# An attention kernel on one core: the setup work inside the first pairs is put in another order on all engines

**Profiler page.** The page is one execution under the profiler, slowest core; times in us unless marked ns, Lnnn a source line. Parts: engine busy times, 40 slices in busy tenths (PEclk is TensorE's granted clock), DMA queues, the critical chain, the costliest instruction groups (busy, mean ns, idle before and its releaser), DMA issues. The chain is left out here.

```text
span 1659.5 us, 31030 instructions
## 1 busy us (share of the span) xinstructions
PE 1615.3 (97%) x8198; PEld 811.3 (49%) x8198; DVE 1133.8 (68%) x2344; ACT 967.1 (58%) x1445; POOL 641.9 (39%) x635
## 2 busy tenths in 40 slices
PE   7778999999999999999999999999999999999998
PEld 4334444544544544554554554454454454455454
DVE  4667777667667667667666766766766766766664
ACT  4545665665665656656556556566566565665653
POOL 2242553434543433454433454443454343322120
PEclk9989999999999999999999999999999999999999
DMA  7445764465554564555545556446445455454543
GB/s 231 77 88 93 143 128 85 90 131 109 106 105 91 110 130 90 101 99 120 115 94 98 105 114 129 86 90 131 95 95 104 92 109 105 91 89 87 108 92 81
DMA packets 628258, 175.73 MB, mean 106 GB/s; under 512 B 604544, under 2 KB 627200, under 8 KB 628224
## 3 DMA queue, kind: packets, MB, share of 16 engines
q1 hardware_dynamic: 628224, 175.32, 52.8%
HBM read 16.91 MB, written 8.39 MB: 15 GB/s over the span
## 5 line engine op out<-in xcount | busy, mean ns | idle before, releaser
L437 PE MATMUL ps<-probs_t,x_nat 128*128 128x512 f16 x3072 | 714.7, 379 | 0.1
L387 PE MATMUL ps<-x_turn,q_t 128*128 (+1 forms) x2688 | 646.2, 380 | 11.3 <-DVE row_max L962 7.2
L717 ACT ACTIVATE wqk<-score,exp_bias,exp_scale 128x1024 f16<-128x1024 f32 x256 | 317.7, 1241 | 370.1 <-DVE exp_bias L990 363.8
L931 DVE TENSOR_TENSOR wqk<-score,wqk 128x1024 f16<-128x1024 f32 x256 | 319.6, 1248 | 293.9 <-ACT score L719 293.8
L437 PEld LDWEIGHTS ps<-probs_t,x_nat 128*128 (+1 forms) x3072 | 300.8, 98 | 349.9 <-issue 1.4
L387 PEld LDWEIGHTS ps<-x_turn,q_t 128*128 128x128 f16 x2688 | 261.6, 98 | 320.2 <-issue 12.0
L711 ACT ACTIVATE wqk<-ps 128x512 f32<-128x512 f32 x384 | 226.1, 589 | 274.5 <-PE ps L387 274.2
L1167 POOL TENSOR_TENSOR q_s<-q_s 128x256 f32<-128x256 f32 x63 | 50.1, 795 | 859.2 <-ACT q_s L698 859.1
L719 ACT ACTIVATE score<-score,exp_bias,exp_scale 128x1024 f32<-128x1024 f32 x256 | 315.4, 1232 | 0.0
L962 DVE CUSTOM_DVE_ANT_0 score<-wqk,ps,row_max 128x512 f32<-128x512 f32 x256 | 190.7, 745 | 49.1 <-PE ps L387 24.9
L962 DVE CUSTOM_DVE_ANT_0 score<-wqk,ps 128x512 f32<-128x512 f32 x256 | 175.3, 685 | 71.4 <-ACT wqk L711 31.0
(11 more groups left out here) (99 smaller groups left out, 735.9 us busy)
## 6 DMA issues: line engine op xcount, KB each, us to landing
probs_t<-wqk SPq DMA_TRANSPOSE x512, 3.2
x_res<-in_x_dram SPq DMA_DIRECT2D x7, 1024.0 KB, 5.6
out_dram<-x_res SPq DMA_DIRECT2D x7, 1024.0 KB, 4.6
wqk<-in_L_conv_W_qkv_dram SPq DMA_DIRECT2D x4, 512.0 KB, 7.5
wo<-in_x_dram SPq DMA_DIRECT2D x2, 1024.0 KB, 5.7
wv<-in_x_dram SPq DMA_DIRECT2D x2, 1024.0 KB, 6.0
x_res<-in_x_dram SPq DMA_DIRECT2D x2, 512.0 KB, 5.7
wv<-in_L_conv_W_qkv_dram SPq DMA_DIRECT2D x2, 512.0 KB, 5.1
```

Source lines behind the costliest of these rows:

```text
L387: mm = pe.matmul(ps[:, bank, :], q_t[:, half, l, left, u * P:(u + 1) * P], x_blocks(k, g, r, n, c), start=(begin and (l, r) == (0, 0)), st ...
L437: mm = pe.matmul(ps[:, Y_BANK + c, :], lhs, probs_t[:, half_of, r, j, :], start=(j == 0 and (l, r) == (0, 0)), stop=(j == JT - 1 and (l, r ...
L717: act.activation(probs_n[:, row, 0, :], score[:, row, :], ACT.Exp, bias=exp_bias[:, row:row + 1], scale=exp_scale[:, half:half + 1]).then_ ...
L931: dve.tensor_tensor(probs_n[:, row, 1, :], score[:, row, :], probs_n[:, row, 0, :], ALU.subtract).then_inc(probs_split, 1)
```

**Old kernel.**

| | before |
|---|---|
| median of 3 runs | 1661.91 us (1661.19 to 1662.98) |
| profiled execution, its own time | 1661.33 us |
| span in its trace | 1659.5 us |
| TensorE busy | 1615.3 us (97%) |
| VectorE / ScalarE / GpSimd busy | 1133.8 / 967.1 / 641.9 us |
| mean granted clock of TensorE | 0.993 |

**Reference program.**

```python
qkv = jnp.einsum('bnc,cd->bnd', xf, W_qkv).reshape(B, -1, h, 3 * C)   # xf: 8 images, 1024 rows, 256 channels; h = 4
q, k, v = jnp.split(qkv, 3, axis=-1)
atten = jnp.einsum('bihd,bjhd->bijh', q, k) * C ** (-0.5)
atten = softmax(atten, axis=2)
res = jnp.einsum('bijh,bjhd->bihd', atten, v).reshape(B, -1, h * C)
res = jnp.einsum('bnd,dc->bnc', res, W_out) + b_out
return (res + xf).reshape(B, H, W, C)
```

**Change tried.** Setup work of image 0's pairs changes places. On TensorE the turned columns of the scales, the queries of the next half and the products M are issued in other units or at other points of them, the first two query products go into banks 0 and 3, and some products into other banks. ScalarE and VectorE follow with their copies, splits, maxima and scale columns; VectorE takes the maxima after a unit's joins and not between them. The maxima of images 2 to 7 are spread over other units. GpSimd makes the sums of queries 3 ahead of image 1's first quarter, and `prepare(0)` and `prepare(1)` both fall into pair 1; SyncE turns quarter 0 in the middle of pair 1 and quarter 1 at its end, where before quarter 0 was turned at the end of pair 0. The loops over images 1 to 7 keep their order.

```diff
--- before.py
+++ after.py
@@ -19,6 +19,8 @@
...
+FIRST_BANKS = (0, 3)
 PREV_BANKS = (0, 1, 6, 7)
...
@@ -298,7 +300,10 @@
...
                 if prep and not early:
-                    turn_quarter(k, i, par)
+                    if first and k == 1:
+                        turn_quarter(0, 0, par)
+                    else:
+                        turn_quarter(k, i, par)
                 if early:
...
@@ -306,7 +311,7 @@
...
                 turn_unit(2 * k + 1, 1, 1, early)
-                if prep and early:
+                if first and k == 1:
                     turn_quarter(k, i, par)
...
@@ -399,7 +404,7 @@
...
                             "p a n q -> p (a n) q")
-                        mm = pe.matmul(ps[:, Q_BANK + c2, :].rearrange("p (n q) -> p n q", n=2), lhs, rhs,
+                        mm = pe.matmul(ps[:, bank, :].rearrange("p (n q) -> p n q", n=2), lhs, rhs,
                                        start=first, stop=(c == CT - 1 and (l, r) == (1, 0)))
...
@@ -451,11 +456,11 @@
...
             a_product(0, 0)
+            turn_column(0, 6)
+            turn_column(1, 7)
             pe.wait_ge(w_in[1], 16)
...
             turn_weights(2, 1, 1)
-            turn_column(0, 6)
-            turn_column(1, 7)
             pe.wait_ge(w_kept_act, 3)
...
@@ -466,14 +471,14 @@
...
             pe.wait_ge(x_first[0], 32)
-            pe.wait_ge(xt_split, 4)
-            q_bank(0, 0, 0)
-            q_bank(0, 0, 1)
+            q_bank(0, 0, 0, FIRST_BANKS[0])
+            pe.wait_ge(a_kept, 1)
+            q_bank(0, 0, 1, FIRST_BANKS[1])
             pe.wait_ge(w_kept_act, 5)
-            pe.wait_ge(a_kept, 1)
-            a_product(3, 2)
+            a_product(1, 2)
             pe.wait_ge(x_first[1], 32)
...
@@ -513,11 +518,11 @@
...
                 if first:
+                    pe.wait_ge(xt_split, 4)
                     pe.wait_ge(w_in[3], 16)
...
                     pe.wait_ge(wv_in, 16 * CT)
-                    pe.wait_ge(q_copied, 2)
                     turn_v(6, 0)
...
@@ -525,8 +530,20 @@
...
                 if not later and half and u == 0:
-                    pe.wait_ge(wv_kept, HEADS)
-                    m_product(5, 2)
+                    pe.wait_ge(m_kept, 1)
+                    pe.wait_ge(ao_scale_ready, 1)
+                    pe.wait_ge(a_split, 2)
+                    q_bank(1, 0, 0, Q_BANK)
+                    q_bank(1, 0, 1, Q_BANK + 1)
+                if first_image and k == 1 and not half and u == 0:
+                    pe.wait_ge(q_copied, 6)
+                    turn_column(3, Q_BANK)
+                    turn_column(4, Q_BANK + 1)
+                if first_image and k == HEADS - 1 and half and u == 1:
+                    pe.wait_ge(q_copied, 2 * (f + 1) + 2)
+                    turn_column(5, Q_BANK + 1)
...
@@ -534,6 +551,8 @@
...
                     pe.wait_ge(summed, 4 * (n - 1) + SUM["12"])
+                if first:
+                    pe.wait_ge(a_kept, 2)
                 score_product(k, half, u, "5", B_BANK, S1, (1, 0, 0), True)
...
@@ -545,9 +564,6 @@
...
                     pe.wait_ge(q_copied, 2 * (2 * PAIRS) if last and half else 2 * (f + 1) + 2)
-                    if first_image and k == HEADS - 1 and half:
-                        turn_column(5, Q_BANK + 1)
                     out_bank(k - 1, 0)
...
@@ -558,28 +574,26 @@
...
                     pe.wait_ge(q_copied, 4)
+                    turn_column(2, Q_BANK + 1)
                     m_product(6, 0)
...
-                    pe.wait_ge(ao_scale_ready, 1)
-                    m_product(4, 3)
+                    m_product(4, 2)
...
                 score_product(k, half, u, "7", U_BANK, S3, (1, 1, 0), False)
-                if first:
-                    pe.wait_ge(a_kept, 2)
-                else:
+                if not first:
                     pe.wait_ge(summed, 4 * (n - 1) + SUM["21"])
...
-                if u == 0 and not (last and half):
+                if not later and half and u == 0:
+                    pe.wait_ge(m_kept, 2)
+                    m_product(5, 3)
+                elif u == 0 and not (last and half):
...
                         pe.wait_ge(wv_kept, 2)
-                    if not later and half:
-                        pe.wait_ge(m_kept, 2)
                     if first_image and half and k < HEADS - 1:
...
@@ -588,8 +602,8 @@
...
                         pe.wait_ge(x_landed, 32 * (k - 1))
-                    q_bank(k + half, 1 - half, 0)
-                    q_bank(k + half, 1 - half, 1)
+                    q_bank(k + half, 1 - half, 0, Q_BANK)
+                    q_bank(k + half, 1 - half, 1, Q_BANK + 1)
                 if u == 1 and (later or half):
...
@@ -597,12 +611,7 @@
...
                 if not later and not half and u == 1:
-                    m_product(7, 1)
-                    turn_column(2, 4)
-                if not later and half and u == 1:
-                    pe.wait_ge(q_copied, 6)
-                    turn_column(3, Q_BANK)
-                    turn_column(4, Q_BANK + 1)
+                    m_product(5, 1)
...
@@ -734,13 +743,13 @@
...
             keep(5, 2, 2, 1)
-            q_copy(0, 0)
-            q_copy(0, 1)
+            q_copy(0, 0, FIRST_BANKS[0])
+            q_copy(0, 1, FIRST_BANKS[1])
...
                            q_s[:, 1:4, :].rearrange("p b q -> p (b q)"), ACT.Copy).then_inc(q0_high, 1)
-            keep_a(2, 3)
+            keep_a(2, 1)
             act.wait_ge(q0_summed, 4)
...
@@ -757,38 +766,43 @@
...
                     keep_v(1, 7)
-                else:
-                    exps(n - 1, 1 - half if u == 0 else half, 1 - u, 1)
                 if not later and not half and u == 1:
...
                 if not later and half and u == 0:
-                    a_part(1)
-                    keep_m(1, 7)
-                    keep_m(2, 5)
+                    keep_m(1, 5)
+                if not first:
+                    exps(n - 1, 1 - half if u == 0 else half, 1 - u, 1)
                 copy(m, "u2", "6", 1, "12")
...
                 if not later and half and u == 0:
-                    keep_m(3, 4)
+                    q_copy(f + 1, 0, Q_BANK)
+                    q_copy(f + 1, 1, Q_BANK + 1)
+                    keep_m(2, 4)
                 if u == 0 and later:
...
                     y_part(f - 2, 1)
+                if not later and not half and u == 1:
+                    a_part(1)
+                if not later and half and u == 0:
+                    keep_m(3, 5)
                 exps(n, half, u, 0)
-                if u == 0 and not (last and half):
-                    q_copy(f + 1, 0)
-                    q_copy(f + 1, 1)
+                if u == 0 and not (last and half) and (later or not half):
+                    q_copy(f + 1, 0, Q_BANK)
+                    q_copy(f + 1, 1, Q_BANK + 1)
                 if not later and half and u == 1:
                     a_part(2)
-                    a_part(3)
                 if first_image and k == 1:
...
                     m_part(2 * half + u)
+                    if not half and u == 1:
+                        a_part(3)
...
@@ -897,21 +911,24 @@
...
             def first_queries():
-                a21, a11, a22, a12, s1, s2, s3, s4 = (q_s[:, i, :] for i in range(8))
-                dve.wait_ge(q_copied, 2)
-                dve.tensor_tensor(s1, a21, a22, ALU.add).then_inc(q0_summed, 1)
-                dve.tensor_tensor(s3, a11, a21, ALU.subtract).then_inc(q0_summed, 1)
-                dve.wait_ge(q0_summed, 1)
-                dve.tensor_tensor(s2, s1, a11, ALU.subtract).then_inc(q0_summed, 1)
-                dve.wait_ge(q0_summed, 3)
-                dve.tensor_tensor(s4, a12, s2, ALU.subtract).then_inc(q0_summed, 1)
-                for i, (first, end, done) in enumerate(((0, 3, q0_split), (3, 7, q_split))):
+                def low(i, first, end, done):
                     dve.wait_ge(q0_high, i + 1)
...
+                a21, a11, a22, a12, s1, s2, s3, s4 = (q_s[:, i, :] for i in range(8))
+                dve.wait_ge(q_copied, 2)
+                dve.tensor_tensor(s1, a21, a22, ALU.add).then_inc(q0_summed, 1)
+                dve.tensor_tensor(s3, a11, a21, ALU.subtract).then_inc(q0_summed, 1)
+                low(0, 0, 3, q0_split)
+                dve.wait_ge(q0_summed, 1)
+                dve.tensor_tensor(s2, s1, a11, ALU.subtract).then_inc(q0_summed, 1)
+                dve.wait_ge(q0_summed, 3)
+                dve.tensor_tensor(s4, a12, s2, ALU.subtract).then_inc(q0_summed, 1)
+                low(1, 3, 7, q_split)
...
@@ -931,11 +948,14 @@
...
-            def row_factors(k_of, g, par):
+            def row_inverses(g, par):
                 dve.wait_ge(probs_ready, GT * (g + 1))
...
+            def row_factors(k_of, g, par):
                 dve.wait_ge(inv_ready, g + 1)
-                dve.tensor_scalar(row_fac[:, par, :], row_inv[:, par, :], res_scale[:, bass.ds(k_of // HEADS, 1)], None,
```

(108 more changed lines are left out.)

**After the run.** The kernel now needs 1.0% less time.

| | before | after |
|---|---|---|
| median | 1662.45 us (4 runs, 1661.19 to 1663.86) | 1645.6 us (4 runs, 1644.84 to 1647.04) |
| profiled execution, its own time | 1661.33 us | 1647.04 us |
| span in its trace | 1659.5 us | 1645.2 us |
| TensorE busy | 1615.3 us | 1613.6 us |
| VectorE busy | 1133.8 us | 1137.6 us |

The ratio after to before is 0.9899, 95% interval 0.9882 to 0.9917: the kernel became 16.85 us faster. The prediction was 1639 us, 22.8 us faster; 1645.6 us lies in the upper part of its range. The profiled execution of after is the slowest of its four, so its span is 14.3 us shorter, 2.5 us less than the medians differ.

What follows compares the result with a forecast made beforehand. TensorE, busy from about 160 us, was taken as the bound, with gains only before that. Gains of 12.5 + 5.5, 2.5 + 0.8 and 3 + 1.5 us (25.8), less 3, gave 1661.9 - 22.8 = 1639 us, range 1631 to 1650.

Steps and rivals of the forecast that it cites:

- TensorE stays busy from about 160 us on: Whole kernel: TensorE's work stays unchanged, so the change can act only on its idle time during scale setup, before 160 us.
- 12.5 us of idle time and 5.5 us of clock from the columns and maxima: Scale setup: moving maxima and scale columns from between joins saves 12.5 of 14.1 us idle and 5.5 of 5.8 clock.
- The first queries: Kernel start: queries no longer wait for the last turned block, 2.5 of 3.8 us, plus 0.8 for an earlier split.
- Image 1's quarter and the sums of queries 3: Waits behind row maxima: quarter no longer holds up transposes, sums precede it on GpSimd; 3 of 6.3 us, 1.5 clock.
- 3 us given back: Loss: pair 0 also bound by exponentials, split, join; two quarters fall into pair 1; maxima come two together; 3 us.
- Each wait is followed by products at half speed: TensorE during scale setup: products behind each of the three waits run at about half speed, 5.8 us of clock.
- The strongest way to the other side: Pair 1's two quarters delay transposes at every unit: 5 us in each of five units, 25 against 22.8, so 1664 us.

**Why the prediction was right in its direction and too large by 6 us.**

**The main cause of the outcome is the one that was forecast: TensorE no longer waits for VectorE's scale columns and spread maxima.** VectorE makes the column of heads 1 to 3 one unit earlier, takes the maxima of M behind the joins of the scores, and makes the column of image 1 ahead of two joins and not behind them. Before the change TensorE waited 4.03 us for a column ahead of a product M, 5.21 us for the spread maxima and 4.87 us for the column ahead of the queries of pair 1. After it these are none, none and 0.42 us. With these three pieces of work put back at once the kernel took 1656.8 us; beside the kernel before of the same runs it kept 5.2 of the 16.85 us. So 11.7 us, some two thirds, are these pieces. The rest is two smaller parts: image 1's quarter with the queries' sums ahead of it, which took 4.3 us off when it alone was put into the kernel before (1662.0 to 1657.7 us), and the first queries, 1.4 us in the traces, which no run isolates.

**Point by point.**

- *TensorE stays busy from about 160 us on, and the change acts ahead of that.* Nearly so. The idle time between 160 and 300 us was 1.3 us before and is 2.6 us after; from 300 to 1600 us there is none in either.
- *12.5 us of idle time and 5.5 us of clock from the columns and maxima, 18 us in all.* The three waits themselves gave 13.7 us, though not quite as the step has it: the maxima of M left the place between the joins, while both columns still stand between two joins and are only made earlier. But the step took them for the gain of the stretch. From the first score through unit (1,0,0) the idle time fell by only 10.8 us and the slow part of the busy time by 5.2 us. New waits had come: 2.99 us for the join at the end of unit (0,0,1), where 0.93 us had been, 1.11 us for ScalarE's copy and 1.47 us for a join in unit (0,1,1). The work moved away from one join stands ahead of another on the same engine: with the column of heads 1 to 3 put back, the 2.99 us fell to 1.84. And not all of the 16.0 us that this stretch gave are these three pieces: with all three put back it was 11.9 us longer, and the query products of pair 1 still ran at full speed, 2.75 us for 4.98.
- *The first queries: 2.5 us from the wait, 0.8 from an earlier split.* Mis-sized. The first score came 1.4 us earlier in the profiled execution. The wait of 3.8 us is gone, but the query products began at 22.70 us, after 22.00 before: the turned columns now precede the transposes of head 1's weights, these began 1.9 us later, and the product behind them took 3.78 us at the lower clock and not 1.89. What made up for it is that the twelve query products took 2.75 us for 4.27, and that the wait for the earlier split behind them was 0.92 us and not 1.51. In executions where the clock was higher there the first score came at about 27.0 us, 2.5 us earlier than before.
- *Image 1's quarter and the sums of queries 3: 3 us of waits and 1.5 of clock.* Right in its cause and near in size when it is alone: 4.3 us by the medians, and in the traces 3.6 us, 2.0 of waits and 1.7 of clock. In the changed kernel it can't be seen, as the next point took it.
- *3 us given back.* **This is the step that failed, by about 4 us.** I had looked for it in pair 0, in the two quarters of pair 1 and in maxima that come two together. Only the last is part of what came, and it was priced too low; the two splits of A that the change also moves into pair 1 were not counted. Between the start of unit (1,0,1) and the start of unit (2,1,0) the kernel before with the quarter's new place alone takes 67.3 us, with VectorE busy for 48.5 us of it; the changed kernel takes 73.5 us with VectorE busy for 56.7 us. The 6.2 us are 3.1 us of idle time and 3.1 us of lower clock. Most of it, 4.6 us, lies in unit (1,1,1), 19.6 us for 14.9. There VectorE waits 3.5 us for ScalarE's part of M in both kernels, but in the changed one a split of A and a second image maximum follow, 2.4 us, and only then the join: TensorE waits 3.59 us for it where it had waited 1.32. Taking these 2.4 us of work out made the wait 1.33 us and the unit 14.9 us, and a wait of 2.95 us appeared in the next unit, to which work had gone; the stretch stayed at 73.1 us. So the cost follows VectorE's work from unit to unit and is not that of one bad place. With the column of image 1 left where it was, 2.8 us of VectorE's work fell before the stretch and the stretch was 3.1 us shorter.

That the length goes by VectorE's load is argued and not shown, as in no kernel was nothing but the load changed, and it holds only roughly. Loads of 56.7, 55.8, 55.6, 53.9 and 48.5 us go with 73.5, 73.1, 71.9, 70.4 and 67.3 us (the third is the kernel with the maxima of M back), so between 55.6 and 56.7 the length moves by 1.5 us, most of it clock; the kernel before, with the quarter in its old place, has 50.2 and 70.9. Nor is the load all work that was moved. Of the 8.2 us between the first and the last, 3.1 are the same instructions taking longer: ten splits of the probabilities 14.9 us for 12.3, and four of M 3.8 for 3.3.

```profile
L948 DVE TENSOR_TENSOR wqk<-score,wqk 128x1024 f16<-128x1024 f32 x10 | 14.9, 1502 | 4.3 <-ACT score L728 4.3
```

```profile
L934 DVE TENSOR_TENSOR wqk<-score,wqk 128x1024 f16<-128x1024 f32 x10 | 12.3, 1226 | 8.2 <-ACT score L722 8.2
```

The first line is of the changed kernel, the second of the one with the quarter alone. In the changed kernel all of the ten that took over 1.3 us ran while GpSimd was at work; no run shows whether that is the cause.

In the stretch as a whole, with all of the 3 us set against it, I had counted 1.5 us won, and 2.6 us were lost: a miss of 4.1 us. The stretch before it missed by 2.0 and the first queries by 1.9 us; these are read from the profiled execution, whose gain is 2.5 us smaller than that of the medians, which is why they come to more than the 6 us that the medians miss.

- *Each wait is followed by products at half speed.* Not always, see below. The lower clock gave back what was counted in the first stretch (5.2 of 5.5 us), but in the second it took 3.1 us against the kernel with the quarter alone, and 1.4 us against the kernel before.

The strongest way to the other side, the two quarters making the transposes late at every unit, did not occur: ScalarE, which had waited 6.2 us for them, waits for none of them in pair 1 after the change.

The sum by the runs: 11.7 us for the three pieces, which already holds what they cost in the second stretch, 4.3 us for the quarter and 1.4 us at the start give 17.4 us, beside 16.85 measured; the prediction had 22.8. That they come so near is no proof that they add: the quarter was measured in the kernel before and the three pieces in the changed one, and the 1.4 us are of one trace.

**What to carry to other kernels.**

Work that is moved out of the way of one wait stands in the way of another on the same in-order engine: price it in the stretch where it lands, by that engine's load there, and not only where it leaves. A wait that is removed can give back little when another engine's chain is nearly as long; here making a column later lengthened one unit by 3.2 us, and the next five took 3.1 us less. A wait of some us on TensorE can cost its length again in clock, but not every time, so its worth is a range even within one kernel.

**What the runs showed of the hardware.**

The lower clock behind a wait is not a fixed price. Up to the end of unit (0,0,1), at some 52 us, the changed kernel and three of the kernels made from it (the maxima of M put back; the column of image 1 put back; work taken out of unit (1,1,0)) have the same work and the same wait of 2.98 or 2.99 us at the end of unit (0,0,1); the nine scores behind it took 3.41 us in the changed kernel and 2.12, 3.45 and 4.02 us in the three. The windows from 50 to 54 us, in the order of 2.12, 3.41, 3.45 and 4.02 us, show granted clocks of 1.00, 0.66, 0.57 and 0.50, where 1.00 is 2.4 GHz and 0.50 is 1.2 GHz:

```profile
50.00:54.00 4.00, 3.02 (x14) 1.33 (x15) 3.43 (x10) 1.86 (x2) 0.00 (x0) 1.00 0.01 2
```

```profile
50.00:54.00 4.00, 1.99 (x5) 0.73 (x6) 3.79 (x8) 0.94 (x2) 0.00 (x0) 0.66 0.01 1
```

```profile
50.00:54.00 4.00, 3.07 (x8) 1.14 (x9) 3.38 (x10) 1.92 (x2) 0.00 (x0) 0.57 0.00 0
```

```profile
50.00:54.00 4.00, 3.05 (x8) 1.13 (x9) 3.40 (x10) 1.89 (x2) 0.00 (x0) 0.50 0.00 0
```

A wait of 3.65 us was followed by full speed in one kernel, and one of 4.87 us by half speed in the kernel before. The Trainium skill, "TensorE: Matmul & The Clock Gate", section "What's actually happening", says that the monitor of activity does not start anew with the kernel, so that the number of slow products at its start differs from run to run. The four lines agree with it, in that they differ in the same way behind a wait in the midst of the kernel; no run shows that this is the reason. It follows for readers of profiles that two executions can differ by 1 to 2 us at one wait without any difference in the kernels up to there, as much as the maxima of M or the column of image 1 were worth by their medians (1.4 and 1.7 us).
